# Two heads' values in one product of 128 weight columns, in the local layers of an eight-core kernel

### Which function is being tuned?

```python
def local_attention(q, k, v):           # b, h=16, n=1024, d=64
    w = WINDOW                          # 32
    nw = n // w
    bq = q.reshape(b, h, nw, w, d)
    bk = k.reshape(b, h, nw, w, d)
    bv = v.reshape(b, h, nw, w, d)
    def look(t):                        # the window before, and its own: 64 keys
        p = jnp.pad(t, ((0, 0), (0, 0), (1, 0), (0, 0), (0, 0)))
        return jnp.concatenate([p[:, :, :nw], p[:, :, 1:]], axis=3)
    bk2, bv2 = (look(bk), look(bv))
...
    sim = jnp.einsum('bhwie,bhwje->bhwij', bq, bk2) * QK_SCALE
    sim = jnp.where(mask, -jnp.finfo(sim.dtype).max, sim)
    attn = jax.nn.softmax(sim, -1)
    out = jnp.einsum('bhwij,bhwje->bhwie', attn, bv2)    # the product that changes
...
for i in range(DEPTH):                  # 6
    x = attn_layer(shift_tokens(x), Wqkv[i], q_scale[i], k_scale[i], Wo[i]) + x
    x = ffn_layer(shift_tokens(x), ln_g[i], ln_b[i], W1[i], b1[i], W2[i], b2[i]) + x
```

### What does the change do?

One product now takes the values of two neighbouring heads as 128 weight columns, and moves the probabilities of both heads (64 columns) through them. Each head's result lies on one half of the partitions for its own 32 columns; the other half of what is computed (one head's values with the other head's probabilities) isn't used. `both` is the view of psO that receives it, 256 columns in each of the two banks, and the turned probabilities move up to columns 256 to 511 of the first bank. ScalarE copies each half of the partitions by its own instruction.

```diff
-        pprT = psO[:, 0, P:3 * P].rearrange("p (c r) -> p c r", c=2)
+        pprT = psO[:, 0, 2 * P:4 * P].rearrange("p (c r) -> p c r", c=2)
+        both = psO[:, :, 0:2 * P].rearrange("p f (c q) -> p f c q", c=2)
@@ weigh
-                for a, odd, far, c in np.ndindex(2, 2, 2, 2):
-                    h, keys, q = 2 * a + c, slice(far * KW, (far + 1) * KW), (2 * a + odd) * WIN
-                    values_ = v[keys, n % VR, h * WD:(h + 1) * WD] if odd else vs[keys, n % VS, h * WD:(h + 1) * WD]
-                    mm = pe.matmul(psO[c * WD:(c + 1) * WD, far, q:q + WIN], values_, prT[keys, n % 2, c, q:q + WIN],
+                for a, odd, far in np.ndindex(2, 2, 2):
+                    pair, keys, q = slice(2 * a * WD, 2 * (a + 1) * WD), slice(far * KW, (far + 1) * KW), (2 * a + odd) * WIN
+                    values_ = v[keys, n % VR, pair] if odd else vs[keys, n % VS, pair]
+                    mm = pe.matmul(both[:, far, :, q:q + WIN], values_, prT[keys, n % 2, :, q:q + WIN],
                                    start=True, stop=True, skip_group_check=True)
@@ evacuate_oT
-                act.activation(oT[:, T % 2, 2 * u:2 * u + 2, :].rearrange("p a (f q) -> p a f q", f=2),
-                               psO[:, :, 0:P].rearrange("p f (a q) -> p a f q", a=2), ACT.Copy).then_inc(s["oT_sb"], 1)
+                for c in range(2):
+                    half_ = slice(c * WD, (c + 1) * WD)
+                    o = act.activation(oT[half_, T % 2, 2 * u:2 * u + 2, :].rearrange("p a (f q) -> p a f q", f=2),
+                                       both[half_, :, c].rearrange("p f (a q) -> p a f q", a=2), ACT.Copy)
+                o.then_inc(s["oT_sb"], 1)
```

### What does the profiler show before the change?

The page is one execution under the profiler, slowest core; times in us unless marked ns, Lnnn a source line. Parts: engine busy times, 40 slices in busy tenths (PEclk is TensorE's granted clock), DMA queues, the critical chain, the costliest instruction groups (busy, mean ns, idle before and its releaser), DMA issues. The chain is left out here.

```text
span 1210.2 us, 43443 instructions; the slowest of 8 cores (1200.7 to 1210.2 us)
## 1 busy us (share of the span) xinstructions
PE 1068.4 (88%) x17007; PEld 772.0 (64%) x17007; DVE 922.2 (76%) x2460; ACT 783.8 (65%) x1877; POOL 581.7 (48%) x958
## 2 busy tenths in 40 slices
PE   5868786799998539999989999999999999999975
PEld 2746674466666326666646777777777777777764
DVE  5589978767775249999759788788888888887841
ACT  3525432456566329999727877878878878878752
POOL 3314423123322300000058878878878878878830
PEclk9789887689999769999979999999999999999995
DMA  9580000001000144432041121221221221211100
GB/s 256 107 104 14 1 2 7 22 29 29 6 4 5 43 129 126 158 115 79 5 143 38 29 90 29 69 87 33 69 88 33 69 87 30 70 33 31 33 20 11
DMA packets 52410, 70.61 MB, mean 58 GB/s; under 512 B 13094, under 2 KB 43312, under 8 KB 51264
## 3 DMA queue, kind: packets, MB, share of 16 engines
q1 hardware_dynamic: 51224, 67.34, 20.2%
q10 hardware_dynamic: 984, 0.50, 0.2%
HBM read 48.16 MB, written 3.62 MB: 43 GB/s over the span
## 5 line engine op out<-in xcount | busy, mean ns | idle before, releaser
L835 POOL TENSOR_TENSOR w_turned<-w_tc,w_tsn 128x512 f32<-128x512 f32 x120 | 152.7, 1273 | 5.7 <-DVE w_tsn L685 5.5
L1697 ACT ACTIVATE a_prT<-a_psE 128x512 f32<-128x512 f32 (+1 forms) x192 | 100.9, 578 | 79.8 <-PE a_psE L1509 75.6
L605 ACT ACTIVATE w_pr<-w_psS,w_nmax 128x64 f32<-128x64 f32 x480 | 112.2, 317 | 42.1 <-DVE w_nmax L700 41.0
L417 PE MATMUL w_psQK<-w_wqkv,w_xsT 128*128 128x512 f32 x240 | 127.0, 612 | 5.8 <-DVE w_tsn L685 5.1
L863 POOL TENSOR_TENSOR w_qk<-w_turned,w_rn 128x512 f32<-128x512 f32 x120 | 128.0, 1067 | 8.0
L2139 DVE CUSTOM_DVE_ANT_0 c_z<-c_ps,c_bt 128x1024 f32<-128x1024 f32 x80 | 97.5, 1220 | 17.8 <-PE c_ps L2060 15.1
L2117 ACT ACTIVATE c_pr<-c_z,c_nmax 128x1024 f32<-128x1024 f32 x80 | 92.6, 1157 | 22.2 <-DVE c_nmax L2139 17.2
L573 ACT ACTIVATE w_sq<-w_psQK 128x512 f32<-128x512 f32 x120 | 72.3, 602 | 35.6 <-PE w_psQK L417 34.5
L707 DVE TENSOR_REDUCE w_zs<-w_pr 128x4 f32<-128x256 f32 x120 | 49.3, 411 | 54.3 <-ACT w_pr L605 54.2
L682 DVE TENSOR_TENSOR w_tc<-w_psQK,w_rot 128x512 f32<-128x512 f32 x120 | 81.8, 682 | 10.5 <-ACT w_sq L573 9.9
L685 DVE TENSOR_TENSOR w_tsn<-w_psQK,w_rot 128x256 f32<-128x256 f32 x240 | 89.4, 414 | 0.0
(11 more groups left out here) (362 smaller groups left out, 2887.2 us busy)
## 6 DMA issues: line engine op xcount, KB each, us to landing
c_bt<-bias SPq DMA_DIRECT2D x16, 768.0 KB, 4.9
w_vs<-w_v SPq DMA_DIRECT2D x120, 96.0 KB, 2.1
w_wqkv<-Wqkv_dram SPq DMA_DIRECT2D x5, 1536.0 KB, 7.1
w_wo<-Wo_dram SPq DMA_DIRECT2D x6, 512.0 KB
w_vs<-w_v SPq DMA_DIRECT2D x96, 32.0 KB, 1.9
V<-x_dram SPq DMA_DIRECT2D x4, 512.0 KB, 8.8
qst<-e_w1T_dram SPq DMA_DIRECT2D x1, 2048.0 KB
kst<-e_w_dram SPq DMA_DIRECT2D x1, 2048.0 KB
```

What stands on the lines that cost most here:

```text
L417: pe.matmul(psQK[:], xsT[:, WIN + t * P:WIN + (t + 1) * P], wqkv[:, b, u, 0:2 * GW], start=True, stop=True)\
L605: e = act.activation(pr[:, n % PR, c, keys], psS[:, c, keys], ACT.Exp, bias=nmax[:, n % 2, c, f:f + 1])
L835: pool.tensor_tensor(turned[:, n % 3], tc[:, n % 2].rearrange(flat), tsn[:, n % 2].rearrange(flat), ALU.add)\
L1697: act.activation(prT[:, j % 2, u, 0:width], psE[n % BANKS][:, 0:width], ACT.Exp).then_inc(s["probs"], 1)
```

### How long did it take before?

| | |
|---|---|
| time, median of 3 (range) | 1215.29 us (1207.9 to 1218.17) |
| profiled execution | 1212.24 us, span of its slowest core 1210.2 us |
| TensorE matmuls, busy | 1068.4 us (88%), 17007 instructions |
| TensorE weight loads | 772.0 us (64%), 17007 |
| VectorE | 922.2 us (76%) |
| ScalarE | 783.8 us (65%), 1877 instructions |
| GpSimd | 581.7 us (48%) |
| local layers | from about 625 us to the end |

### Did it help?

New time over old: 1.0547, so slower.

The changed kernel took 1280.72 us (median of 4, 1280.01 to 1281.44) beside 1215.58 us before, ratio 1.0547 with a 95% interval of 1.0517 to 1.0576: 65 us more. In what follows the times of an experiment, and of the kernel before beside it, are those of executions in which neither die was slower than usual, because some medians hold others. In four of the six experiments (all but the two on the evacuation) the time is that of one execution, but steps within a trace repeat closely: of the 89 items whose products are followed at once by the next mask products, nine in ten have the same duration to 0.03 us.

A forecast was written before the change was run, and what follows sets the result against it. TensorE was taken to bound the local layers. From 1215 us, +4 us for the products and +2 us for the second evacuation in GELU rounds gave about 1221 us, range 1193 to 1252.

The forecast's parts named there:

- ScalarE's slack: Local layers: ScalarE sat idle 53.0 us before the evacuation and 34.9 us before the exponentials, room for most added work.
- What bounds the layers: Local layers, 660 to 1180 us: TensorE sets the pace, busy 507.35 of 520 us; 0.1 us per item is 12 us.
- The two halves of the array's rows work side by side: Products in `weigh`: far and near keys' rows overlap, eight instructions each, 8 x 64 ns = 0.51 us.
- What an instruction costs: Products in `weigh`: 64 ns for 64 moved columns; with drain 0.63 us per item, +4 us in all.
- The second evacuation: ScalarE, each item: two copies replace one, +0.28 us per item, 34 us of work, mostly absorbed, +2 us in all.
- the absorption: ScalarE in the local layers: its idle time takes up most of the 34 us added, except in rounds with GELU.
- The feared wait of `turn_p` for the evacuation: Rounds with GELU and two table loads: `turn_p` waits for ScalarE's evacuation, put at +2 us together with the unabsorbed work.
- That the number of instructions sets the pace of small products: Rival for the products in `weigh`: instruction count, not columns, matters; slot about 0.40 us, kernel 1192 us; no chance of its own.
- That the halves don't overlap: Rival for the products in `weigh`: 16 x 64 ns, 0.5 us more per item, kernel 1275 us; one chance in ten.

### Why was the prediction wrong: the weight loads set the pace, and ScalarE's slack was overrated?

The forecast was 1221 us, range 1193 to 1252, with slower by over 1% at 0.38; measured were 1280.72 us beside 1215.58, ratio 1.0547 (1.0517 to 1.0576).

The main cause: the products' pace is set by the weight columns that each part of the array has to load. A product with 64 rows and 64 weight columns takes one quarter of the array, one with 128 weight columns a half. The change gives each half 128 columns to load where each quarter had 64, and the slot, the time for which an item's products hold TensorE, went from 0.60 to 1.04 us, 53 us for 120 items. The rest is the second evacuation, which costs 24.5 us by itself in the kernel before.

**What bounds the layers: right.** TensorE was taken to set the pace of the local layers. Its matmuls are busy 509.72 of 520 us after the change as they were 507.35 before it, and each 0.1 us more per item of the 120 did cost about 12 us: with the products of the far keys' half of the rows all ahead of those of the near keys' half, an item's products took 0.49 us more and the kernel 56 to 59 us more.

**The two halves of the array's rows work side by side: right.** The same run shows it: with all far keys first, then all near keys, the kernel took 1336.92 us in place of 1281. Instructions start 112 ns apart within one half, and 56 ns apart on average when the halves are in turn.

**What an instruction costs: wrong, and this is the main cause.** The sum was 8 instructions in each half times 64 ns, the time of 64 moved columns: a slot of 0.63 us per item, +4 us in all. The slot became 1.04 us: 8 times 112 ns, and about 0.15 us for the start and the drain. The 112 ns are the load of 128 weight columns. With 32 columns moved in place of 64 the slot was still 1.01 us; with 64 weight columns loaded in place of 128, the number of instructions and the moved columns unchanged, it fell to 0.61 us and the kernel to 1233.58 us beside 1209.46. So the prediction named the doubled weight columns and then gave them no price. The recorded weight loads of these products also show it: 135 ns long before the change and 188 ns after it in the median. The Trainium skill has a price, in "TensorE: Matmul & The Clock Gate", LDWEIGHTS (loading the stationary operand): columns divided by 1.2, in ns, whatever the number of rows. By that estimate 128 columns take 107 ns and 64 columns 53 ns. The runs agree to 5 ns: 112 ns, and 58 ns.

The trace of before already held the answer. 32 instructions in 0.48 us are 15 ns each, but they went to four quarters, and in each quarter they start 58 ns apart. The moved columns explain less than half of that. The 1.02 us that `project` takes hold a drain too: the next product starts 0.86 us after its start, so a column takes 0.84 ns in place of the forecast's 1.0, and 32 of them take 27 ns. The load of 64 weight columns explains the 58. The change leaves the columns to load as they were, 32 x 64 = 16 x 128 = 2048 per item, but spreads them over two places of the array in place of four. Hence the time nearly doubles although half of the instructions are gone. A quarter of 64 x 64 at 58 ns, four at a time, gives 15 ns; a half of 64 x 128 at 112 ns, two at a time, gives 56 ns. The Trainium skill says in "TensorEngine Tiling (Array Packing)", Key Properties, that different tiles can load and multiply in parallel; that agrees with both figures, and with the run in which the halves weren't in turn. With the second head's columns put back in quarters of their own, 64 moved columns each, the slot was 0.63 us and the kernel 1236.24 us, so the half of the result that isn't used costs next to nothing by itself.

**By what sum the time is explained.** The products cost 0.44 us times 120, 53 us by the slot. With one evacuation in place of two the changed kernel took 1255.4 to 1260.3 us, ratio 1.0364 (1.0319 to 1.0408), that is about 44 us over the kernel before. Most of the difference to 53 us lies in a wait before the turning of the next tile, 1.24 us from the projection's start in most tiles before and 0.86 us after: these steps took 31.1 us in all before and 24.9 us after, so some 6 us were idle already and took up a part. The other 3 us are spread over smaller waits. With 24.5 us for the second evacuation the sum is about 68 us; measured were 65 beside 1215.58 us, or 68 beside the 1212.7 us of the executions next to these experiments.

**The second evacuation: the rounds right, the size and the wait wrong.** It was taken as 0.28 us of ScalarE per item, nearly all absorbed, with +2 us from the rounds with GELU. With it alone, in the kernel before, the kernel took 1237.2 us beside 1212.7: +24.5 us. Two steps of the sum failed. The price: the next instruction started 0.28 us after the one evacuation's start, but 0.79 us after the first of the two, so it is 0.51 us per item, 2 us per tile. The trace of before had this too: behind its other copies of 64 partitions, those into xsT, the next instruction doesn't start before the copy has ended. And the absorption: idle time summed over the stretch was set against the added work, but in the round with GELU and its two table loads of 1.28 us ScalarE has next to none (0.06 us in the median of the 6 us from the first table load on, before the change). There the output projection waits for the GELU, on TensorE 0.39 us per tile later than before, and the turning of the normed tile waits for ScalarE's evacuation of x, 0.32 us per tile; with 0.07 us in the projection itself that is about 23 us over 30 tiles. The feared wait of `turn_p` for the evacuation didn't come: from the turning of q and k to `turn_p` it is 0.49 us in most rounds, before and after.

**The rivals.** That the number of instructions sets the pace of small products (1192 us) is refuted: with 16 or 32 instructions of 64 weight columns the slot was 0.61 and 0.63 us. That the halves don't overlap (1275 us) had one chance in ten and came nearest to the time, by luck: the halves do overlap. Its price was summed from the forecast's 0.63 us and not from today's 0.60; 16 x 64 ns and 0.12 us of drain are 1.14 us, 0.54 us or 65 us more than before.

**What stays open.** Why copies of 64 partitions don't let the next instruction start early, as copies of 128 do, wasn't tested. And the kernel with the columns in quarters took 26.8 us more than before where two evacuations alone cost 24.5; its slot, 0.03 us longer, is worth 3 us, but the 26.8 us come from one execution of either kernel.

### What carries over to other kernels?

Count for a stream of small float32 products what every place of the array has to load, not only what it moves: here 64 weight columns took 58 ns and 128 took 112 ns, and 64 moved columns hid behind either. Merging two products into one of twice the weight columns saved instructions but not columns to load, and gave up the second place that loaded at the same time. Before saying what an instruction costs, divide the time of a group by the instructions that each place got of it, not by all: eight in 0.12 us looked like 15 ns each, but each of four quarters got two. And price an added instruction of a full in-order engine in the stage where it has no idle time: 120 added evacuations of 0.38 us cost 24.5 us, although that engine was busy only four fifths of the stretch.

### What was not expected of the hardware?

Doubling the moved columns from 32 to 64 was nearly free, both in quarters (slot 0.60 to 0.63 us) and in halves (1.01 to 1.04 us); the move showed only once per item, ahead of a half's second instruction. Two evacuations of 64 partitions each, one behind the other, took 0.77 us and let the next instruction start after 0.79 us, while after a single one of 128 partitions the next started 0.11 us before its end; the second thus cost 0.51 us, more than the duration of either.
